# Order of the early Adj products, two GpSimd splits swapped, and three final scalings on ScalarE

### Which function is being tuned?

```python
# x: (8, 1024, 64), adj: (1024, 1024), Wq, Wk, Wv: (64, 64)
Q = einsum('bnc,oc->bno', x, Wq) + bq
K = einsum('bnc,oc->bno', x, Wk) + bk
V = einsum('bnc,oc->bno', x, Wv)
score = softmax(einsum('bnc,bmc->bnm', Q, K), axis=1)
out = einsum('bnm,bmc->bnc', einsum('bnm,mc->bnc', score, adj), V)
return layernorm(x + out)          # over the 64 channels
```

### What was edited?

Three places. On TensorE, the low part of Adj is multiplied in the same chunk's turn for chunks 0 to 3, where before it came one chunk later; the products stay the same and all accumulate into the same banks. On GpSimd, `split_x(1)` goes ahead of `split_adj(3)`. In part 0 of the last batch, GpSimd scales node chunks 0 to 2 and ScalarE chunks 3 to 5, with one activation (Copy, scale from a tile) for each.

```diff
+POOL_SCALES = slice(0, 3)
+ACT_SCALES = range(3, 6)
...
-                for k in range(NCH - 1):
-                    for group in EARLY_ORDER:
-                        high(group, k)
-                    if k > 0:
+                for k, products in enumerate((
+                        ((high, 0), (x_low_part, 0), (adj_low_part, 0)),
+                        ((high, 1), (adj_low_part, 1), (x_low_part, 1)),
+                        ((high, 2), (x_low_part, 2), (adj_low_part, 2)),
+                        ((high, 3), (x_low_part, 3), (adj_low_part, 3)),
+                        ((high, 4), (x_low_part, 4)),
+                        ((high, 5), (adj_low_part, 4), (x_low_part, 5)),
+                        ((high, 6), (adj_low_part, 5), (x_low_part, 6)))):
+                    for of, chunk in products:
                         for group in EARLY_ORDER:
-                            adj_low_part(group, k - 1)
-                    for group in EARLY_ORDER:
-                        x_low_part(group, k)
+                            of(group, chunk)
                     if k == PROJECT_AT:
                         project(0)
...
             part = LAST_PARTS[0]
+            act.wait_ge(last_centered, 1)
+            act.wait_ge(last_rstd_done, 1)
+            for k in ACT_SCALES:
+                last = nc.scalar.activation(y[:, k, :], y[:, k, :], ACT.Copy, scale=last_rstd[:, k:k + 1])
+            last.then_inc(last_scaled, 1)
+            act.wait_ge(last_scaled, 1)
             act.wait_ge(last_normalized[0], 1)
             act.dma_start(out[LAST][:, columns(part)], y[:, chunks_of(part), :]).then_inc(out_stored, 16)
...
+            split_x(1)
             split_adj(3)
-            split_x(1)
             split_adj(4)
...
+            at = POOL_SCALES
+            span = [P, at.stop - at.start, C]
             nc.gpsimd.tensor_tensor(y[:, at, :], y[:, at, :], last_rstd[:, at].unsqueeze(2).broadcast_to(span),
                                     ALU.mult).then_inc(last_normalized[0], 1)
```

More of the change, by code:

```diff
@@ L208, in gnn_resnorm_kernel @@
         end_centered = sem("end_centered")
+        last_scaled = sem("last_scaled")
         last_normalized = [sem(f"last_normalized{i}") for i in range(2)]
```

### What does the profiler show before the change?

How to read it: one execution, slowest core, us unless ns; L and a number is a source line. 1 busy time by engine, 2 the same in 40 slices (tenths; PEclk the granted TensorE clock), 3 DMA queues, 4 the chain that set the end, 5 groups by cost and what they waited for, 6 DMA issues and landing times.

```text
span 173.0 us, 3272 instructions
## 1 busy us (share of the span) xinstructions
PE 166.1 (96%) x1248; PEld 106.3 (61%) x1248; DVE 128.1 (74%) x256; ACT 104.8 (61%) x180; POOL 72.0 (42%) x66
## 2 busy tenths in 40 slices
PE   7899999999999999999999999999999999999970
PEld 7688889989888887444545645454564454343550
DVE  1449395988798885778789969978996899244553
ACT  4667407687698761877955867886586588002220
POOL 0799990633605420041040734280072055918143
PEclk9999999999999999999999999999999999999999
DMA  5999782500340142306025034304501201221111
GB/s 158 318 392 406 207 297 61 138 0 4 70 114 0 26 101 75 111 20 162 0 46 139 0 118 116 72 2 118 126 4 61 61 0 66 61 78 44 61 66 61
DMA packets 9344, 17.13 MB, mean 99 GB/s; under 512 B 1264, under 2 KB 2672, under 8 KB 9328
## 3 DMA queue, kind: packets, MB, share of 16 engines
q1 hardware_dynamic: 9184, 16.72, 32.0%
q10 hardware_dynamic: 144, 0.20, 0.3%
HBM read 10.62 MB, written 2.10 MB: 73 GB/s over the span
## 4 chain that ended last, share of the span: by engine, by line
PE 92%; DMA 2%; DVE 2%; SPq 1%; ACT 1%; issue 0%; DVEq 0%
PE acc L453 29%; PE scores L370 28%; PE acc L438 16%; PE scores L385 6%; PE acc L480 4%; PE scores L332 3%; PE acc L464 3%; PE acc L385 3%; DMA x_nodes<-xn 2%; DVE stats L761 1%; PE scores L464 1%; SPq L252 0%; DVE y L756 0%; DVE moments L768 0%; PE scores L480 0%
## 5 line engine op out<-in xcount | busy, mean ns | idle before, releaser
L556 ACT ACTIVATE probs<-scores,neg_max 128x1024 f32<-128x1024 f32 x64 | 71.5, 1117 | 38.3 <-DVE neg_max L659 38.3
L659 DVE TENSOR_REDUCE neg_max<-scores 128x1 f32<-128x1024 f32 x64 | 75.0, 1217 | 11.2 <-PE scores L370 11.2
L453 PE MATMUL acc<-probs,ax_scaled 128*64 128x512 f32 x224 | 51.5, 597 | 0.0
L453 PEld LDWEIGHTS acc<-probs,ax_scaled 128*64 128x64 f32 x224 | 14.9, 137 | 26.2 <-issue 25.9
L831 POOL TENSOR_TENSOR ax_scaled<-ax,recip 128x512 f32<-128x512 f32 (+2 forms) x8 | 7.5, 936 | 48.0 <-DVE recip L676 38.8
L370 PE MATMUL scores<-qk_high,k_high 64*128 64x512 f32 x64 | 27.0, 421 | 0.0
L370 PE MATMUL scores<-qk_high 64*128 64x512 f32 x64 | 26.9, 421 | 0.0
L370 PE MATMUL scores<-qk_high,qk_low 64*128 64x512 f32 x64 | 24.9, 389 | 0.0
L370 PE MATMUL scores<-qk_low,qk_high 64*128 64x512 f32 x64 | 24.9, 389 | 0.0
L370 PE MATMUL scores<-qk_low,k_high 64*128 64x512 f32 x64 | 24.9, 389 | 0.0
L370 PE MATMUL scores<-qk_high,k_low 64*128 64x512 f32 x64 | 24.9, 389 | 0.0
(11 more groups left out here) (79 smaller groups left out, 253.6 us busy)
## 6 DMA issues: line engine op xcount, KB each, us to landing
adj_raw<-adjT SPq DMA_DIRECT2D x5, 512.0 KB, 6.5
x_nodes<-xn SPq DMA_DIRECT2D x8, 256.0 KB, 5.1
x_half<-xT SPq DMA_DIRECT2D x8, 256.0 KB, 2.9
k_high<-qk_high SPq DMA_DIRECT2D x16, 128.0 KB, 2.3
k_low<-qk_low SPq DMA_DIRECT2D x16, 128.0 KB, 2.4
x_own<-x_rows SPq DMA_DIRECT2D x8, 256.0 KB, 2.6
out<-normed SPq DMA_DIRECT2D x7, 256.0 KB, 2.0
early_raw<-adj_early SPq DMA_DIRECT2D x8, 192.0 KB, 4.8
```

The costliest lines, as they stand in the source:

```text
L453: last = nc.tensor.matmul(acc[rows(h), b % 2, :], ax_scaled[:, b % 2, j, :], probs[:, b % HEAD, j, h * BANK:(h + 1) * BANK], start=(j == 0 ...
L556: nc.scalar.activation(probs[:, par, j, :], buffer_of(j)[:, :, :].rearrange("p h m -> p (h m)"), ACT.Exp, bias=neg_max[:, par, j:j + 1], a ...
L659: nc.vector.tensor_reduce(neg_max[:, batch % HEAD, j:j + 1], buffer_of(j)[:, :, :].rearrange("p h m -> p (h m)"), AX_X, ALU.max, negate=Tr ...
```

### What were the times without the change?

| what | before |
|---|---|
| time, median of 3 runs | 175.53 us (175.18 to 175.57) |
| the profiled execution's own time | 174.84 us |
| its span | 173.0 us |
| PE / DVE / ACT / POOL busy | 96% / 74% / 61% / 42% |
| chain of waits that ended last | PE 92%, DMA 2%, DVE 2%, SPq 1%, ACT 1% |
| PE busy from 23 to 50, 50 to 80, 80 to 120, 120 to 160 us | 27.00 of 27, 30.00 of 30, 39.96 of 40, 40.00 of 40 us |
| last of the eight `early_low` splits on GpSimd | begins at 18.0 us |
| `split_adj(3)`, then `split_x(1)` on GpSimd | 18.95 to 21.34, then 21.29 to 23.26 us |
| second `k_low` copy | issued at 19.9 us, landing 2.3 to 2.4 us later |
| first score matmuls on PE | 22.83 us |
| one ScalarE copy of 128x128, of 128x384 | 0.28, 0.49 us |
| the table load at the start of ScalarE | 1.28 us |

### Faster or slower?

The kernel needs nearly the same time, 0.45% less.

| | before | after |
|---|---|---|
| time, median of 22 runs each on the same chips | 175.16 us | 174.46 us |
| ratio | | 0.9955, 95% interval 0.9942 to 0.9968 |
| the profiled execution's own time | 174.84 us | 174.51 us |
| its span | 173.0 us | 172.6 us |
| last copy of the mix's input (128x128) on ScalarE begins, and what the span still takes from there | 167.24 us, 5.76 us | 167.21 us, 5.39 us |

The change makes the kernel 0.45% faster, 0.79 us of 175.53 (0.56 to 1.02 by the interval). The ratio leaves out one run of the changed kernel, 177.55 us, which was in a slower state. The two profiled executions differ by 0.4 us of span only, and nearly all of that lies behind the last copy on ScalarE: up to there the changed kernel is 0.03 us ahead.

The account below looks back on a forecast made before the run. The prediction took TensorE to bound the kernel from about 7 us until the last batch. 175.53 less 0.65 us in the head and 0.1 us at the end gave 174.8 us, range 174.4 to 175.4.

Parts of the forecast that it names:

- 0.65 us in the head: Before chunk 1: Adj's low part of chunk 0, 0.68 us of work, fills TensorE's 0.66 us idle; 0.65 us off.
- 0.1 us at the end: Last batch: GpSimd's scaling shrinks from 0.83 to about 0.45 us, ScalarE's store issues near 170.4 instead of 170.48; 0.1 us.
- the condition under which the prediction's 0.65 us was to be kept: Behind the head: all later inputs of TensorE, such as the copies of K, must come 0.65 us sooner too.
- the way to a slower kernel: First scores: late K copies lose the head's gain; end: late ScalarE scalings or 1.28 us table load; about 176.5 us.

Follow-up runs that it names:

- the head alone: Kernel before with only TensorE's new order of early products and the swapped GpSimd splits, the last batch's end as before: ratio 0.9985 (0.9963 to 1.0006).

### Why was the prediction right in direction and nearly in sum, and wrong in its terms?

The change was forecast to give 0.65 us in the head and 0.1 us at the end, from 175.53 to 174.8 us. Measured was a ratio of 0.9955, 0.79 us of 175.53, and 174.46 against 175.16 us in the same 22 runs. That the sum came so near is luck: one term was too small and the other, as far as the runs show, too large.

**The end was mis-sized: 0.1 us was forecast, 0.37 measured.** With GpSimd and ScalarE sharing the six scalings and the head left as before, the kernel took 0.39 us less (ratio 0.9978, 0.9962 to 0.9993). From ScalarE's last copy to the end of the span it took 5.39 us in the whole change and 5.34 to 5.44 in the five other traces with this end, against 5.76 and 5.75 in the two with the old one. The step that failed is "three ScalarE calls of some 0.22 us, begun at 169.65, issue their store near 170.4, where the last issue was at 170.48", counted as 0.1 us. The issue was about right: 170.31 us, with the calls begun at 169.47 and 0.81 us long together. But the sum stopped at the issue. What ends the kernel is the landing, and the last store to land before was SyncE's 64 KB. It was issued 0.15 us behind ScalarE's 192 KB and took 2.2 us to land. VectorE's scaling fell from 0.62 to 0.30 us, as forecast, beside a GpSimd scaling of 0.51 instead of 0.83 us; its store is then issued 0.36 us sooner, goes ahead of the large one and lands in 1.6 us, and the large one in 1.9 instead of 2.0. The last landing moved from 172.7 to 172.2 us by the rounded figures. How much of this is the earlier issue and how much the order of the two stores was not tried apart.

**The head's mechanism was right, its 0.65 us holds only for some executions.** Forecast was that Adj's low part of chunk 0, three pairs of matmuls, fills the wait (the hole) of TensorE before chunk 1 and that everything behind moves up by as much. The hole is the cause: with chunk 0's low part taken out of it again and all else as changed, the time was that of the changed end alone (0.9978; 0.40 us above the whole change, with 0.35 either way). In two traces with chunk 1 starting at 7.55 us in both, the first scores began at 23.33 us with the hole open and at 22.61 with it filled, a difference of 0.72 us, of which 0.59 were left at ScalarE's last copy. But the prediction took the length of the hole from one trace as a constant. In the changed kernel's own trace the six pairs ahead of the hole took 2.32 us and not 1.65, the third of them 0.42 us where later ones take 0.23; they closed the hole to some 0.12 us by themselves, the low part began at 7.08 us and not 6.41, and the first scores came at 22.73 us against 22.83. Without warm-up products, where the first pairs were slow in both traces, filling the hole and leaving it open measured alike (1.0003 and 1.0000, each within 0.0028). The hole can be longer than in the trace of the kernel before, too: there chunk 1 began at 7.07 us, in four other traces with warm-up products at 7.55 to 7.82, with 1.3 to 1.7 us between the six pairs and chunk 1. The head alone measured 0.26 us with an interval from a gain of 0.65 to a loss of 0.11; the whole change less the end's 0.37 leaves 0.42 us of 0.79 for it. That this is a mean over slow and fast beginnings, and over copies of K in time and late, is an estimate that fits these traces, not something that was counted run by run.

**The copies of K did not come sooner by as much as TensorE did.** They were forecast to land near 21.7 us for scores near 22.2. In the changed kernel, where TensorE was only 0.10 us ahead, `k_low` was issued at 18.7 and 19.4 us, in time. But in the trace with the head alone it was issued from 19.61 us, only 0.13 us sooner than with the hole open (19.74), while TensorE had come 0.72 us ahead: the two issues of `k_high` just ahead of it took 2.17 us there and 1.60 with the hole open. The last copy landed near 22.6, and TensorE lost 0.1 us. In the trace with GpSimd's splits swapped back TensorE stood ready at about 22.87 us and began its scores at 23.39, 0.5 us lost. These are the two traces that had both the filled hole and fast first pairs, so the condition under which the prediction's 0.65 us was to be kept was missed in both.

**The swapped splits** had `x_low` of batch 1 ready at 20.95 us, as forecast ("about 21"). What that is worth was not settled: with the splits swapped back and all else as changed, the kernel took 0.9971 (0.9955 to 0.9988) of the time before, and in its trace the late copies of K hid the late split.

**Of the way to a slower kernel** one part was seen, the late copies of K, at 0.1 and 0.5 us in the two traces above. The other did not come about: no table was loaded between ScalarE's last copies and its scalings, which took 0.81 us for three.

The main cause of the measured 0.79 us is thus double: about 0.37 us from an earlier last landing, shown by the kernel with the end alone and by the traces, and the rest, about 0.4 us on average and up to 0.72 at the first scores in one pair of traces, from work put into TensorE's one hole.

### What carries over to other kernels?

Follow the end of a kernel to the last landing, not to the last issue: here a small store issued just behind a large one took 2.2 us to land and 1.6 just ahead of it, so freeing the engine whose result it carries was worth more than the earlier issue shows. A hole at the start of a kernel has no fixed length; where the matmuls ahead of it may run at either pace, or the data behind it land sooner or later, take its gain from several traces and pair those in which the waiting work starts at the same time. When TensorE comes sooner, look at which transfers came sooner with it, and which only by a fraction.

### What did the runs show of the hardware that was not expected?

- Behind 3.7 us of warm-up products the first six pairs of matmuls took 1.65 us in one execution and 2.32 us in another, and 2.69 us without warm-up products (two traces), each at a granted clock given as 1.00; the steps from pair to pair show it, the clock of the stretch does not.
- The 64 KB store on SyncE's queue landed in 2.1 to 2.2 us when issued 0.14 to 0.15 us behind ScalarE's 192 KB (two traces), and in 1.6 us when issued 0.18 to 0.19 us ahead of it (six traces). The Trainium skill, "DMA: Bandwidth & Descriptors", section "Issuing engines are not separate DMA queues", has transfers of both engines run interleaved on the same 16 DMA engines, which would let the large store delay the small one; these landings agree with it. No run changed the order alone.
- TensorE could begin chunk 1, which waits for its x to be loaded and rounded, at 7.07 us in one trace and at 7.55 to 7.82 us in four others with the same loads and fast first pairs, so the hole was between 0.66 and about 1.7 us long there.
- The first two issues of `k_high` on SyncE's queue took 1.16 to 2.17 us together, and the two of `k_low` behind them 1.23 to 1.24 us each time. What made the first vary stays open.
